# A decoder layer on one core: Wq folded into the keys once per batch, and one row's weight and bias given to GpSimd

## The chip, the cores and the metric

The kernel runs on one core of a Trainium2 chip. It is one launch; its time is the device time in microseconds (us) of that launch. Three runs of the kernel before gave 2634.59, 2635.80 and 2636.12 us. Engines are named as the profile names them: PE is TensorE, PEld its weight loads, DVE is VectorE, ACT is ScalarE, POOL is GpSimd, SP is SyncE, which issues the DMAs.

## The reference, cut to what matters

The input `x` has 2 batches of 2048 rows of 512. A Mamba-like mixer (first phase) is followed by a layer norm; its result is `q` below. The second phase is a cross attention onto 77 context rows of each batch, 16 heads of 64, and then a quantised feed-forward with two layer norms of its own.

```python
def _L0_xattn_ref(q, kv, Wq, Wk, Wv, Wo, bo):
    qh = (q @ Wq).reshape(B, N, 16, 64).transpose(0, 2, 1, 3)
    kh = (kv @ Wk).reshape(B, M, 16, 64).transpose(0, 2, 1, 3)
    vh = (kv @ Wv).reshape(B, M, 16, 64).transpose(0, 2, 1, 3)
    scores = jnp.einsum('bhnd,bhmd->bhnm', qh, kh) * 64 ** (-0.5)
    attn = jax.nn.softmax(scores, axis=-1)
    out = jnp.einsum('bhnm,bhmd->bhnd', attn, vh)
    return out.transpose(0, 2, 1, 3).reshape(B, N, 1024) @ Wo + bo
# feed-forward, on the normalised rows
h = layernorm(x2, ln1_g, ln1_b)             # 512 wide, then quantised to integers
h = bitlinear(h, w1, b1)                    # 2048 wide
h = jax.nn.gelu(h)
h = layernorm(h, ln2_g, ln2_b)              # 2048 wide, then quantised
o = bitlinear(h, w2, b2)                    # 512 wide
```

## The kernel before, in words

**First phase** (`mixer`): 64 iterations, each a pair of heads of one block of 512 rows. Beside them, one piece at a time, it prepares the weights of the second phase: `part`, `part_low`, `part_round` take 48 pieces (16 to sum absolute values of w1 and w2, 16 that split Wq and Wo into a high and a low float16 part, 16 that round w1 and w2). SP stores the split parts to `qo_parts` in DRAM and the rounded ones to `w_whole`. Near its end the first phase makes the keys `KB` (zero-padded pairs of heads, 154 columns for each of 8 pairs and each batch) and the values `V`, both in the tensor `late`.

**Second phase** (`attention_ffn`): the 4096 rows go through as 32 chunks of 128 rows. A turn `m` works on up to seven chunks at once, each at another stage: chunk m is transposed and multiplied by Wq, chunk m-1 goes through softmax, m-2 is multiplied by the values and by Wo, m-3 is normalised and quantised (the row `hx`, 512 wide), m-4 is multiplied by w1 (`hidden`, four groups of 512), goes through Gelu and its mean and variance, m-5 is normalised with `g2`, `n2` (2048 wide) and quantised, m-6 is multiplied by w2, normalised and stored. There are 38 turns. The first 8 are written out (`m` is an int), 24 run in a loop of 3 passes (`Fori`) with 8 turns in each, the last 6 are written out again. In turns 6 to 31 all stages are live: full turns. Every engine works through its part of a turn strictly in the order in which the function `turn` of its block writes it, and waits at semaphores for the others.

PE's order in a full turn (L1587 to L1684): the scores of chunk m-1 (L1592, 8 float32 products of 154 columns), the transposes of `hq` (L1602), the transposes of the probabilities (L1615) in two halves with the w1 products (L1626) between, the transposes of x (L1635), the products with the values (L1645), the transposes of `h2q` (L1658), the product with Wq (the 96 float16 products at L1439 to L1441 with `xhi`, `xlo`, `wqhi`, `wqlo`), the w2 product (L1676), the Wo product (L1439 to L1441 with `ohi`, `olo`).

DVE's order (L1766 to L1902): the row maxima of the scores (L1770), two groups of `hidden` (L1762), the subtraction of the maxima (L1782), two more groups of `hidden`, `xlo` (L1790), `olo` (L1796), the sum of the exponentials (L1803), then a wait for Gelu and the mean `nm` (L1809), `hr` (L1812), statistics of row d (L1814), the maximum of the 2048-wide row (L1817), small steps, the scaling L1837, the normalised row `hx` (L1840, after a power taken by POOL), `nmr` (L1843), `hx` times `g1` (L1846), the output row (L1852), `hx` plus `n1` (L1856), the output's statistics, the maximum of `hx` (L1862), its quantisation to `hq` (L1883), then the sum after Wo (L1889), its statistics and `x2` (L1902, after another power of POOL).

ACT's order (L1690 to L1731): `hqT` (L1693), the four copies of the turned probabilities (L1697), the exponential (L1701), `xhi` (L1704), `ohi` (L1708), Gelu (L1713), `h2T` (L1717), the squares (L1720), `qT` (L1724), the normalisation (L1728), `h2q` (L1731). A table load stands ahead of the exponential and ahead of Gelu.

POOL's order (L1536 to L1568): the 2048-wide row times `g2` and plus `n2` (L1542, L1544), x plus `bo` (L1549), the probabilities times `hr` (L1554), powers (L1534) for rows e, d, f and c, `x2` plus `b2` (L1568).

Of the kernel before, what the change touches and what calls it, by code (L numbers as in the profile page):

```python
# [47 lines left out]
ABS, SPLIT, ROUND = (KD * DF + KF * DM) // PIECE, (KD * DI + KI * DM) // 512, (KD * DF + KF * DM) // PIECE  # L48
# [3 lines left out]
def mixer(nc, x_d, norm_d, winT_d, conv_d, convb_d, dtb_d, alog_d, dskip_d, gnorm_d, woutT_d, cum_d, ecum_d, w_d, x1_d,  # L52
          ctxT_d, wk_d, wv_d, wq_d, wo_d, w1T_d, w2T_d, qo_d, w12_d, late, k127, B, NB):
# [4 lines left out]
    with ctx:  # L58
# [13 lines left out]
        def turned(blk, k):  # L72
# [5 lines left out]
        wp = [sb(f"wp{i}", [P, FILLS, 2, KD, P], F16) for i in range(2)]  # L78
# [69 lines left out]
            "part_in0 part_in1 part_in2 part_act part_dve part_out0 part_out1 abs_full abs_read wstep ctx_in kv_in kv_full kput vput kzero "  # L148
# [72 lines left out]
        def _(sp):  # L221
# [18 lines left out]
            def keep_weights(n):  # L240
                sp.wait_ge(S["lo_cut"], (n + 1) * FILLS)
                sp.dma_start(w_d[n], wp[n % 2][:, :, :, :, :].rearrange("p i s k n -> p (i s k n)")).then_inc(S[f"w_out{n % 2}"], 16)

            def load_weights(m):
                sp.wait_ge(S["pj_full"], (m - 1) * FILLS)
                if m < PAIRS + 2:
                    sp.wait_ge(S[f"w_out{m % 2}"], 16 * PAIRS // 2)
                sp.dma_start(wp[m % 2][:, :, :, :, :].rearrange("p i s k n -> p (i s k n)"), w_d[m % PAIRS]).then_inc(S[f"w_in{m % 2}"], 16)
# [33 lines left out]
            def piece_of(s):  # L282
# [25 lines left out]
            def keep_part(s):  # L308
# [5 lines left out]
                if at < SPLIT:  # L314
                    sp.dma_start(qo_d[at // (SPLIT // 2), :, :, at % (SPLIT // 2), :],
# [26 lines left out]
            for it in range(N):  # L342
                blk, j = it // PAIRS, it % PAIRS
                if it >= PAIRS - 2 and it + 2 < N:
                    load_weights(it + 2)
# [1023 lines left out]
SCALE = HD ** -0.5  # L1369
LAST = 6  # L1370


def attention_ffn(nc, x1_d, qo_d, w12_d, late, k127, bo_d, g1_d, n1_d, b1_d, g2_d, n2_d, b2_d, out_d, B, NB):
# [7 lines left out]
    with ctx:  # L1381
# [6 lines left out]
        wqhi = sb("wqhi", [P, KD, DI], F16)  # L1388
        wqlo = sb("wqlo", [P, KD, DI], F16)
        wohi = sb("wohi", [P, KI, DM], F16)  # L1390
        wolo = sb("wolo", [P, KI, DM], F16)
        w1q = sb("w1q", [P, KD, DF], BF16)
# [15 lines left out]
        hq = sb("hq", [P, DM], BF16)
# [3 lines left out]
        squares = sb("squares", [P, DF], BF16)  # L1412
# [9 lines left out]
        st = {n: sb("st" + n, [P, 4, 6]) for n in "cdef"}  # L1422
# [538 lines left out]
```

## Time and profile before

| what | value |
|---|---|
| median of three runs | 2635.8 us |
| the profiled execution's own time | 2634.43 us |
| its span, first to last instruction | 2632.7 us |
| mean granted TensorE clock | 0.981 |
| PE busy | 2504.6 us, 95% |
| DVE busy | 2175.0 us, 83% |
| ACT busy | 1808.6 us, 69% |
| POOL busy | 1070.3 us, 41% |
| first instruction of the second phase | 1718.6 us |
| first full turn (6), first turn of the end (32), last instruction | 1837.4, 2503.3, 2632.7 us |

Busy is the time in which at least one instruction of the engine was running; PE's matmuls overlap, so a busy PE can still be waited for. A row of the timeline gives start in us, length in us, engine, source line, operation, what it writes and reads, their shapes and how many instructions were merged into the row; in brackets stands the idle time of the engine before it, and what ended it.

### The profile page before, as it was taken

What the parts mean: (1) busy time and instruction counts of PE and PEld (TensorE: products, weight loads), DVE (VectorE), ACT (ScalarE), POOL (GpSimd) and SP (SyncE); (2) the same over time, 40 slices, a digit from 0 to 9 for tenths busy, and PEclk for the clock granted to TensorE, in tenths of its full rate; (3) what the DMA queues carried; (4) which work ended last, traced back from release to release, by engine and by line L of the source; (5) the groups of instructions that cost most, each with busy time, mean ns of one, the idle gap of its engine ahead of it and who ended that gap; (6) DMA issues with size and microseconds to landing.
All of it is one profiled execution on the core that took longest, in us unless ns stands there. A gap on an engine that the chain in (4) does not pass through costs nothing. (4 is left out here: it accounts for less than half of the span.)

```text
span 2632.7 us, 51215 instructions
## 1 busy us (share of the span) xinstructions
PE 2504.6 (95%) x18661; PEld 1594.6 (61%) x18722; DVE 2175.0 (83%) x4011; ACT 1808.6 (69%) x2864; POOL 1070.3 (41%) x1242
## 2 busy tenths in 40 slices
PE   7999999999999999999999999869999999999974
PEld 4555566566566566566566656557767677676742
DVE  7999688888889888888889978527888888888876
ACT  7887587587587687587678657415777677777753
POOL 1223233243332232333333323214766757666763
PEclk9999999999999999999999999989999999999997
DMA  6553343332343343253253243050000000000000
GB/s 189 182 180 108 137 148 132 121 142 99 123 142 116 130 148 129 92 178 131 100 184 145 82 142 114 21 220 13 22 21 22 22 21 22 25 18 25 13 13 16
DMA packets 98970, 255.84 MB, mean 97 GB/s; under 512 B 10400, under 2 KB 40224, under 8 KB 89376
## 3 DMA queue, kind: packets, MB, share of 16 engines
q1 hardware_dynamic: 98720, 252.54, 28.1%
q8 instruction: 153, 2.51, 0.4%
q14 instruction: 97, 0.79, 0.1%
HBM read 214.23 MB, written 38.27 MB: 96 GB/s over the span
## 5 line engine op out<-in xcount | busy, mean ns | idle before, releaser
L986 DVE SCALAR_TENSOR_TENSOR m_xbc<-m_raw,m_cw,m_xbc 128x512 f32<-128x512 f32 x960 | 810.6, 844 | 144.3 <-ACT m_xbc L755 122.9
L212 PE MATMUL m_pj<-m_xs,m_wp 128*128 128x512 f16 x1536 | 584.5, 381 | 5.2 <-ACT m_zb L765 4.0
L213 PE MATMUL m_pj<-m_xs,m_wp 128*128 128x512 f16 x1536 | 583.8, 380 | 0.0
L214 PE MATMUL m_pj<-m_xs,m_wp 128*128 128x512 f16 x1536 | 583.5, 380 | 0.0
L415 POOL COPY m_tails<-m_raw 128x3 f32<-128x3 f32 x320 | 92.1, 288 | 755.2 <-ACT m_xbc L755 754.9
L754 ACT ACTIVATE m_raw<-m_pj 128x512 f32<-128x512 f32 x320 | 188.8, 590 | 188.7 <-PE m_pj L214 188.3
L214 PEld LDWEIGHTS m_pj<-m_xs,m_wp 128*128 128x128 f16 x1536 | 150.7, 98 | 182.5 <-issue 2.2
L212 PEld LDWEIGHTS m_pj<-m_xs,m_wp 128*128 128x128 f16 x1536 | 153.8, 100 | 165.7 <-issue 9.2
L760 ACT ACTIVATE m_xbc<-m_xbc 128x512 f32<-128x512 f32 x320 | 201.0, 628 | 74.8 <-DVE m_xbc L986 73.7
L755 ACT ACTIVATE m_xbc<-m_pj,m_cb,m_cw 128x512 f32<-128x512 f32 x320 | 246.7, 771 | 0.0
L213 PEld LDWEIGHTS m_pj<-m_xs,m_wp 128*128 128x128 f16 x1536 | 150.6, 98 | 152.7 <-issue 1.4
L1439 PE MATMUL a_bank<-a_xhi,a_wqhi 128*128 128x128 f16 x1024 | 179.6, 223 | 9.6 <-DVE a_xlo L1790 9.6
L1440 PE MATMUL a_bank<-a_xlo,a_wqhi 128*128 128x128 f16 x1024 | 179.5, 223 | 0.0
L1441 PE MATMUL a_bank<-a_xhi,a_wqlo 128*128 128x128 f16 x1024 | 179.4, 223 | 0.0
L788 ACT ACTIVATE m_dec<-m_cumB,m_ncum 128x128 f32<-128x128 f32 x512 | 162.1, 390 | 0.7
L1544 POOL TENSOR_TENSOR a_big<-a_big,a_n 128x2048 f32<-128x2048 f32 x32 | 145.5, 4546 | 2.5
L1542 POOL TENSOR_TENSOR a_big<-a_big,a_g 128x2048 f32<-128x2048 f32 x32 | 145.6, 4548 | 0.0
L443 POOL TENSOR_TENSOR m_sqsum<-m_sqsum,m_sq 128x512 f32<-128x512 f32 x56 | 72.0, 1285 | 169.7 <-ACT m_sq L774 169.7
L1676 PE MATMUL a_bank<-a_w2q,a_h2T 128*128 128x512 bf16 x483 | 120.2, 406 | 18.4 <-ACT a_h2T L1717 17.1
L1626 PE MATMUL a_bank<-a_w1q,a_hqT 128*128 128x512 bf16 x480 | 119.6, 392 | 16.8 <-DVE a_big L1762 12.6
L436 POOL TENSOR_TENSOR m_ybuf<-m_xD,m_yi 128x512 f32<-128x512 f32 x64 | 103.6, 1619 | 68.5 <-DVE m_yhl L1132 56.8
L679 PEld LDWEIGHTS m_sc<-m_xbc 128*128 128x128 f32 x1024 | 123.3, 192 | 10.5 <-issue 3.3
(243 smaller groups left out, 5866.2 us busy)
## 6 DMA issues: line engine op xcount, KB each, us to landing
m_wp<-parts SPq DMA_DIRECT2D x56, 1536.0 KB, 8.5
m_cumB<-cums SPq DMA_DIRECT2D x64, 512.0 KB, 3.7
m_ecB<-ecums SPq DMA_DIRECT2D x128, 128.0 KB, 3.0
parts<-m_wp SPq DMA_DIRECT2D x8, 1536.0 KB, 7.9
m_xin<-in_x SPq DMA_DIRECT2D x8, 1024.0 KB, 11.1
m_xr<-in_x SPq DMA_DIRECT2D x8, 1024.0 KB, 7.2
x<-m_xr SPq DMA_DIRECT2D x32, 256.0 KB, 2.0
late<-in_w1T SPq DMA_DIRECT2D x16, 512.0 KB, 5.3
```

Of the source, the lines that this page charges most:

```text
L212: eng.matmul(out, ahi(k), bhi(k), start=(k == 0), stop=False)
L213: eng.matmul(out, ahi(k), blo(k), start=False, stop=False)
L214: mm = eng.matmul(out, alo(k), bhi(k), start=False, stop=(k == n - 1))
L754: act.activation(raw[t % 2][:, CONV - 1:CONV - 1 + T], pj[t % 2][:, :], ACT.Copy, scale=1 / WSCALE)
L755: act.activation(xbc[n % 2][:, t * T:(t + 1) * T], pj[t % 2][:, :], ACT.Identity, scale=cw3[:, ch:ch + 1], bias=cb[:, ch:ch + 1]).then_inc ...
L760: act.activation(xbc[n % 2][:, t * T:(t + 1) * T], xbc[n % 2][:, t * T:(t + 1) * T], ACT.Silu).then_inc(S["silu"], 1)
L788: ins = act.activation(dec[:, h, c * P:(c + 1) * P], cumB[:, h, c * P:(c + 1) * P], ACT.Exp, bias=column("ncum", it, h, c))
L986: dve.scalar_tensor_tensor(out=acc, in0=raw[t % 2][:, k:k + T], scalar=cw[:, ch:ch + 1, k], in1=acc, op0=ALU.mult, op1=ALU.add).then_inc(S ...
L1439: eng.matmul(out, a_hi(k), b_hi(k), start=(k == 0), stop=False)
L1440: eng.matmul(out, a_hi(k), b_lo(k), start=False, stop=False)
L1441: mm = eng.matmul(out, a_lo(k), b_hi(k), start=False, stop=(k == n - 1))
L1542: pool.tensor_tensor(hid, hid, g2[:, :], ALU.mult).then_inc(S["g2_mul"], 1)
```

## The change

In the second phase the scores are q Wq (kv Wk)^T. Before, each chunk's q Wq was computed, then multiplied by the keys. After, Wq is multiplied into the keys once for each batch (`fold`), which gives `kf`, 512 x 1232 for each batch, split into a high and a low float16 part; each chunk's x (also split) is multiplied by it directly, in three groups of 462, 462 and 308 columns, 12 products each. Parts:

1. Wq is no longer split in the first phase: 8 of the 48 pieces go. The raw Wq is loaded at the end of the first phase into the place of the mixer's weights (`wide`).
2. Turn 0: 32 transposes of Wq (`turn_wq`), and in turns 0 and 1 the folding, 24 groups (64 products), each followed by an ACT copy and a DVE subtraction.
3. PE's order in a turn: the scores of chunk m are made in turn m, in the place of the Wq product; the transposes of x come ahead of the w1 products.
4. DVE: all four `hidden` groups, the maxima and `xlo` come ahead of the subtraction of the maxima. ACT: `hqT` after the first copy; the exponential after `ohi`; Gelu after `h2T`; the two copies `qT` are gone.
5. The f1 row (`hx` times `g1`, plus `n1`) is done by POOL in turns 6 to 31 and by DVE in the others; POOL takes power d ahead of power e. In the turns 35 and 36 DVE does the `g2`, `n2` steps.

```diff
-ABS, SPLIT, ROUND = ..., (KD * DI + KI * DM) // 512, ...
+ABS, SPLIT, ROUND = ..., KI * DM // 512, ...
+            sp.wait_ge(S["pj_full"], (N - 1) * FILLS)
+            sp.dma_start(wq[:, 0:KD - 1, :], raw_q[:, 0:KD - 1, :]).then_inc(S["wq_in"], 16)
+            sp.wait_ge(S["pj_full"], N * FILLS)
+            sp.dma_start(wq[:, KD - 1:KD, :], raw_q[:, KD - 1:KD, :]).then_inc(S["wq_in"], 16)
...
+        def on_vector(age, cc):
+            return age is None and cc >= 3
+        def row_on_vector(m):
+            return isinstance(m, int) and (m < LAST or m >= NCH)
...
# POOL
+                if live(3, age, cc):
+                    power("d", m - 3, "dst_", 3)
                 if live(4, age, cc):
                     power("e", m - 4, "est", 2)
-                if live(3, age, cc):
-                    power("d", m - 3, "dst_", 3)
+                if live(3, age, cc) and not row_on_vector(m):
+                    pool.wait_ge(S["dst_"], (m - 3) * CH["dst_"] + 4)
+                    pool.tensor_tensor(hx, hx, g1[:, :], ALU.mult).then_inc(S["dst_"], 1)
+                    pool.wait_ge(S["dst_"], (m - 3) * CH["dst_"] + 5)
+                    pool.tensor_tensor(hx, hx, n1[:, :], ALU.add).then_inc(S["dst_"], 1)
                 if live(6, age, cc):
                     power("f", m - 6, "fst_", 4)
...
# PE
+            def turn_wq():
+                for j in range(KI):
+                    for k in range(KD):
+                        tr = pe.transpose(bank[j][:, k * P:(k + 1) * P], wq[:, k, j * P:(j + 1) * P], ident[:, :])
+                    tr.then_inc(S["wq_T"], 1)
+            def fold(b, k):
+                for gr in range(3):
...
+                    for i, j in enumerate(range(gr * PER_BANK, min(PAIRS, (gr + 1) * PER_BANK))):
+                        mm = pe.matmul(dst[:, i * PW:(i + 1) * PW], wqT[:, j, k * P:(k + 1) * P], KB[:, b, j, :], start=True, stop=True)
+                    mm.then_inc(S["fold_full"], 1)
...
-                if live(1, age, cc):
-                    pe.wait_ge(S["q_put"], 2 * m)
-                    for j in range(PAIRS):
-                        mm = pe.matmul(bank[j // PER_BANK][:, o:o + PW], qT[:, j, :], KB[:, b, j, :], start=True, stop=True)
...
                 if live(0, age, cc):
                     pe.wait_ge(S["xlo"], m + 1)
+                    for gr in range(3):
+                        _, _, w, cols = fold_part(b, 0, gr)
+                        if live(1, age, cc):
+                            pe.wait_ge(S["p_sub"], (m - 1) * 3 + gr + 1)
+                        split_matmul(pe, bank[gr][:, 0:w], lambda k: xhi[:, k, :], lambda k: xlo[:, k, :],
+                                     lambda k: kf[:, b, 0, k, cols], lambda k: kf[:, b, 1, k, cols], KD).then_inc(S["sc_full"], 1)
...
# ACT, after ohi
+                if live(1, age, cc):
+                    act.wait_ge(S["p_sub"], m * 3)
+                    act.activation(pr[...], pr[...], ACT.Exp, scale=SCALE / KSCALE).then_inc(S["p_exp"], 1)
                 if live(6, age, cc):
                     for gr in range(2):
                         act.wait_ge(S["h2_T"], (m - 6) * 2 + gr + 1)
                         act.activation(h2T[:, gr * 1024:(gr + 1) * 1024], bank16[5 + gr], ACT.Copy).then_inc(S["h2T_put"], 1)
                 if live(4, age, cc):
+                    act.wait_ge(S["h1_set"], (m - 4) * 4 + 4)
+                    act.activation(hid, hid, ACT.Gelu, accum_out=gsum[:, :]).then_inc(S["gelu"], 1)
                     act.wait_ge(S["est"], (m - 4) * CH["est"] + 1)
                     act.activation(squares[:, :], hid, ACT.Square, bias=nm[:, 0:1], accum_out=gsq[:, :]).then_inc(S["squared"], 1)
...
# DVE
                 if gelued:
                     hidden(0)
                     hidden(1)
+                if softmax:
+                    for gr in range(3):
+                        h0, nh, src = heads_of(gr)
+                        dve.wait_ge(S["sc_full"], (m - 1) * 3 + gr + 1)
+                        dve.tensor_reduce(hm[:, h0:h0 + nh], src, AX.X, ALU.max).then_inc(S["pstep"], 1)
+                if gelued:
+                    hidden(2)
+                    hidden(3)
...
+                if live(0, age, cc):
+                    dve.wait_ge(S["xhi"], m + 1)
+                    dve.tensor_tensor(xlo[...], bank[7][:, :], xhi[...], ALU.subtract).then_inc(S["xlo"], 1)
...
+                if whole and on_vector(age, cc):
+                    dve.wait_ge(S["h_norm"], m - 5 + 1)
+                    dve.tensor_tensor(hid, hid, g2[:, :], ALU.mult).then_inc(S["g2_mul"], 1)
+                    dve.wait_ge(S["g2_mul"], m - 5 + 1)
+                    dve.tensor_tensor(hid, hid, n2[:, :], ALU.add).then_inc(S["n2_add"], 1)
...
-                if quantised:
+                if quantised and row_on_vector(m):
                     behind("dst_", m - 3, 4)
                     dve.tensor_tensor(hx, hx, g1[:, :], ALU.mult).then_inc(S["dst_"], 1)
...
+                if output:
+                    averaged("f", "fst_", m - 6, 2)
+                    behind("fst_", m - 6, 3)
+                    dve.tensor_scalar(vr["f"][:, :], mv["f"][:, 1:2], EPS, None, ALU.add).then_inc(S["fst_"], 1)
                 if quantised:
                     behind("dst_", m - 3, 6)
                     dve.tensor_reduce(mx[:, 0:1], hx, AX.X, ALU.max, apply_absolute_value=True).then_inc(S["dst_"], 1)
```

## Rows read from the trace of the kernel before

**Rows 1.** Windows: us, busy time of PE, PEld, DVE, ACT, POOL, clock, DMA.
```profile
400.00:450.00 50.00, 50.00 (x366) 30.61 (x364) 45.02 (x88) 38.36 (x70) 15.21 (x29) 1.00 0.31 110
2200.00:2250.00 50.00, 49.73 (x477) 35.97 (x480) 43.60 (x95) 37.26 (x43) 34.04 (x19) 1.00 0.06 22
```

**Rows 2.** Timeline of PE in a full turn.
```profile
2181.95 0.22 PE L1439 MATMUL a_bank<-a_xhi,a_wqhi 128*128 128x128 f16 x1
...
2187.53 3.40 PE L1676 MATMUL a_bank<-a_w2q,a_h2T 128*128 128x512 bf16 x15
...
2195.95 2.27 PE L1592 MATMUL a_bank<-late,a_big 128*128 128x154 f32 x16
...
2201.95 1.89 PE L1626 MATMUL a_bank<-a_w1q,a_hqT 128*128 128x512 bf16 x8
```

**Rows 3.** Timeline of DVE over one full turn.
```profile
2199.57 1.57 DVE L1770 TENSOR_REDUCE a_hm<-a_bank 128x6 f32<-128x462 f32 x3
2201.06 1.40 DVE L1762 SCALAR_TENSOR_TENSOR a_big<-a_bank,a_k,a_b 128x512 f32<-128x512 f32 x2
2202.38 1.56 DVE L1782 TENSOR_TENSOR a_big<-a_bank,a_hm 128x462 f32<-128x462 f32 x3
...
2205.72 0.69 DVE L1790 TENSOR_TENSOR a_xlo<-a_bank,a_xhi 128x512 f16<-128x512 f32 x1 [0.46 <-ACT a_xhi L1704]
...
2210.16 0.15 DVE L1809 TENSOR_SCALAR a_nm<-a_gsum 128x1 f32<-128x1 f32 x1 [1.21 <-ACT a_big L1713]
...
2213.97 0.15 DVE L1831 TENSOR_SCALAR a_vre<-a_gsq 128x1 f32<-128x1 f32 x1 [0.31 <-ACT a_squares L1720]
...
2215.98 0.55 DVE L1840 TENSOR_SCALAR a_big<-a_big,a_mvd,a_rsd 128x512 f32<-128x512 f32 x1 [0.44 <-POOL a_rsd L1534]
...
2219.03 0.67 DVE L1862 TENSOR_REDUCE a_mx<-a_big 128x1 f32<-128x512 f32 x1
...
2224.62 1.57 DVE L1770 TENSOR_REDUCE a_hm<-a_bank 128x6 f32<-128x462 f32 x3
```

**Rows 4.** Timeline of ACT in the same turn.
```profile
2203.97 1.24 ACT L1701 ACTIVATE a_big<-a_big 128x1232 f32<-128x1232 f32 x1
...
2206.83 1.28 ACT L1713 ACT_TABLE_LOAD   x1
2208.12 1.91 ACT L1713 ACTIVATE a_big<-a_big 128x2048 f32<-128x2048 f32 x1
...
2210.03 1.92 ACT L1717 ACTIVATE a_h2T<-a_bank 128x1024 bf16<-128x1024 bf16 x2
```

**Rows 5.** Timeline of POOL in the same turn.
```profile
2209.99 1.27 POOL L1549 TENSOR_TENSOR a_big<-a_big,a_bo 128x512 f32<-128x512 f32 x1
...
2214.20 1.38 POOL L1534 TENSOR_TENSOR a_rse<-a_vre,a_half 128x1 f32<-128x1 f32 x1 [0.73 <-DVE a_vre L1831]
```

**Rows 6.** Timeline of POOL and DVE in the last turns.
```profile
2576.79 4.58 POOL L1542 TENSOR_TENSOR a_big<-a_big,a_g 128x2048 f32<-128x2048 f32 x1
...
2577.13 4.53 DVE L1883 TENSOR_SCALAR a_hq<-a_big 128x512 bf16<-128x512 f32 x1
...
2602.19 4.72 DVE L1898 TENSOR_SCALAR a_ob<-a_ob,a_mvf,a_rsf 128x512 f32<-128x512 f32 x1 [0.66 <-POOL a_rsf L1534]
```

**Rows 7.** Timeline of PE and DVE around three idle times.
```profile
1782.71 0.29 PE L1439 MATMUL a_bank<-a_xhi,a_wqhi 128*128 128x128 f16 x1 [1.80 <-DVE a_xlo L1790]
...
1845.77 1.89 PE L1626 MATMUL a_bank<-a_w1q,a_hqT 128*128 128x512 bf16 x8 [1.54 <-DVE a_big L1762]
...
2304.16 1.57 DVE L1770 TENSOR_REDUCE a_hm<-a_bank 128x6 f32<-128x462 f32 x3 [4.42 <-issue]
```

**Rows 8.** Timeline of PE at the start of the second phase.
```profile
1727.02 1.08 PE L1635 MATMUL a_bank<-a_ident,a_big 128*128 128x128 f32 x4 [13.93 <-DMA a_wqlo<-qo_parts]
...
1755.17 2.34 PE L1592 MATMUL a_bank<-late,a_big 128*128 128x154 f32 x16 [0.78 <-ACT a_big L1724]
...
1837.42 2.26 PE L1592 MATMUL a_bank<-late,a_big 128*128 128x154 f32 x16
```

More of the change, by code:

```diff
@@ L75, in mixer @@
         made = [sc[0], sc[1], psY, sc[0]]
-        wp = [sb(f"wp{i}", [P, FILLS, 2, KD, P], F16) for i in range(2)]
+        each = FILLS * KD * P
+        wp = [wide[:, i * each:(i + 1) * each].bitcast(F16).rearrange("p (i s k n) -> p i s k n", i=FILLS, s=2, k=KD) for i in range(2)]
+        flat_wp = [wide[:, i * each:(i + 1) * each].bitcast(F16) for i in range(2)]
         wdt = sb("wdt", [P, 2, KD, H], F16)
@@ L1369, with attention_ffn @@
 SCALE = HD ** -0.5
+KSCALE = 16.0
+FOLDS = KD * 3
 LAST = 6
[L1373 removed]
+def attention_ffn(nc, x1_d, o_d, w12_d, wide, late, k127, bo_d, g1_d, n1_d, b1_d, g2_d, n2_d, b2_d, out_d, B, NB):
     assert B == 2
@@ L1537, in turn @@
                 c = cc % NC
-                if live(5, age, cc):
+                if live(5, age, cc) and not on_vector(age, cc):
                     hid = h1[:, (cc - 5) % 2, :]
@@ L1636, in turn @@
                     tr.then_inc(S["xT"], 1)
+                if live(4, age, cc):
+                    pe.wait_ge(S["hqT_put"], m - 4 + 1)
+                    if not isinstance(m, int) or m >= 7:
+                        pe.wait_ge(S["fst_"], (m - 7) * CH["fst_"] + 1)
+                    first_product(0)
+                    first_product(1)
+                if live(2, age, cc):
+                    turn_p(2)
+                    turn_p(3)
+                if live(4, age, cc):
+                    first_product(2)
+                    first_product(3)
+                if isinstance(m, int) and m == 0:
+                    fold(0, KD - 1)
+                if isinstance(m, int) and m == 1:
+                    fold(1, 1)
                 if live(2, age, cc):
@@ L1740, in behind, with fold_low @@
                 dve.wait_ge(S[chain], ch * CH[chain] + at)
+            def fold_low(b, k):
+                for gr in range(3):
+                    g, made, w, cols = fold_part(b, k, gr)
+                    dve.wait_ge(S["fold_hi"], g + 1)
+                    dve.scalar_tensor_tensor(out=kf[:, b, 1, k, cols], in0=made[:, 0:w], scalar=KSCALE, in1=kf[:, b, 0, k, cols],
+                                             op0=ALU.mult, op1=ALU.subtract).then_inc(S["fold_lo"], 1)
             def averaged(name, chain, ch, first):
@@ L1775, in turn @@
                     hidden(1)
+                if softmax:
+                    for gr in range(3):
+                        h0, nh, src = heads_of(gr)
[4 more added lines that the diff above has]
+                    hidden(3)
+                if second:
+                    fold_low(1, 0)
+                if live(0, age, cc):
+                    dve.wait_ge(S["xhi"], m + 1)
+                    dve.tensor_tensor(xlo[:, :, :].rearrange("p k t -> p (k t)"), bank[7][:, :],
+                                      xhi[:, :, :].rearrange("p k t -> p (k t)"), ALU.subtract).then_inc(S["xlo"], 1)
+                if first:
+                    fold_low(0, KD - 1)
                 if softmax:
```

264 lines of the change are left out of this document (144 added, 120 removed).

## The prediction, made before the changed kernel was run

> **What bounds the kernel now.** I read the windows by stage first, then the timelines of one full turn on PE, DVE, ACT and POOL side by side, then the turns at both ends. In the first phase PE is busy in all 50.00 of 50 us while DVE and ACT are not [rows 1]: PE sets the pace there, and work taken from the others gives nothing back. In the second phase PE shows 49.73 of 50 us [rows 1], which invites the reading that PE is the bound there too. The timeline of DVE says otherwise. A full turn is 25.05 us long (2199.57 to 2224.62, [rows 3]), and it can be summed without PE:
>
> - From the end of `x2` (2199.5) DVE does maxima, two groups of `hidden` and the subtractions and is through at 2203.94 [rows 3]; the exponential starts at 2203.97 [rows 4].
> - ACT then goes on without an idle moment: exponential, `xhi`, `ohi`, table load at 2206.83, Gelu at 2208.12 to 2209.94, with some 0.15 for its sum [rows 4]. DVE waits for it 1.21 us, and `nm` starts at 2210.16 [rows 3]. That is 10.59 us from 2199.57.
> - `nm` to `hx` is 5.82 us (with waits of 0.31 and 0.44), `hx` to the maximum of `hx` 3.05, from there to the next turn's first maximum 5.59 [rows 3]. The sum is 25.05.
>
> So two things are close to binding at once: a loop through DVE, ACT and POOL, which closes at 25.05, and PE, which just fits into it. What an edit is worth depends on both.
>
> **PE's part of a full turn.** The Wq product runs from 2181.95 to 2187.3, 5.4 us; the scores from 2195.95 to about 2198.05, 2.1 us [rows 2]. They go. In their place come 36 float16 products over 3 x 4 x (462 + 462 + 308) = 14,784 columns. Eight w1 products of 512 columns take about 1.73 us (1.89 less the tail of the last) [rows 2], 0.42 ns a column; so 6.25 us. PE's work falls by 1.2 us, to 23.85. The moved transposes and products are the same ones.
>
> **The loop in the changed order.** I add the same pieces in the new order, from the end of `x2`:
>
> - DVE: four groups of `hidden` (1.32 for two, [rows 3]), maxima 1.49, `xlo` 0.61, subtractions 1.56: 6.3 us until the exponential may start, against 4.4. ACT's table load stands after `ohi`, which waits for the value products; these end near 4.2, so the table load ends near 6.4: no later. I take 6.45.
> - ACT (lengths less the 0.1 by which the next one starts before a row's end): exponential 1.14, then `h2T` 1.81 (new ahead of Gelu), table load 1.29, Gelu 2.04 [rows 4]: `nm` at 12.7 instead of 10.6, +2.1. In that time DVE has only `olo` and a sum to do, and idles some 3.7 us: nothing that DVE has behind `nm` can go ahead, since it works in order.
> - `nm` to `hx`: power d is now taken first and the squares are long ready, so the waits of 0.31 and 0.44 [rows 3] go: -0.75.
> - `hx` to its maximum: DVE gives up two operations of 0.60 us. POOL takes 1.27 for such a 512-wide operation [rows 5]. 0.55 + 1.27 + 1.27 and three hand-overs of 0.05 to 0.09 make 3.3, against 3.05. DVE's `nmr`, the output row and its statistics (about 1.8 us) lie beside it, so it waits about 1.1. Power e stands ahead of `g1` in POOL's queue. Before, it took 1.38 us beside L1837 [rows 5]; it may run into `hx`, up to 0.4 more. I take +0.3.
> - The last piece loses the 0.22 of the statistics that moved ahead.
>
> The sum is 25.05 + 2.1 - 0.75 + 0.3 - 0.22 = 26.5 us, bounds 26.2 and 26.8. That the row left DVE saves 1.2 us of its work, and costs a little time. PE, with 23.85, has 2.3 us idle in each turn, just before the transposes of `hq`, for which it now waits.
>
> **The clock.** Before, full turns run at a granted clock of 1.00 [rows 1], 2.4 GHz. Idle times of this size are seen at other places: after 1.80 us of idle PE the small products ran at 1.2 GHz (0.29 us instead of 0.22), after 1.54 us eight products of 512 columns kept full speed (1.89 us) [rows 7]. A new idle time of 2.3 us lies above both. Where the clock falls to 1.2 GHz, the w1 products double from 3.5 to 7 us and delay the later groups of `hidden` and with them the whole loop. I work that delay out as 1.4 us (the first group has 1.1 us in hand, the last is 1.4 us late). It also fills the idle time, so that the next turn may be spared. Bounds 0 and 1.5; I take it in a third of the turns, +0.5: 27.0 us a turn.
>
> 26 full turns (6 to 31) at +1.95 are +50.7. A stall of DVE of 4.42 us at a border of the loop [rows 7] stands in both kernels (two of them); PE's catching up after them is now covered, -2.
>
> **Start of the second phase**, turns 0 to 5. Away: PE's wait for the parts of Wq (it starts at 1727.02 after 13.93 us idle, [rows 8], and the phase's first instruction is at 1718.6, the constants that PE needs take about 1 more), -7.3. Added: 32 transposes, at 1.08 us for four [rows 8] 8.6, at full clock 4.3; 64 products of the fold at 2.1 / 8 [rows 2], 16.8, with copies on ACT and DVE that keep pace. Back: shorter turns, 6 x 1.2 at most, less what DVE doesn't allow, -4; and in turns 0 and 1, where PE sits idle and runs its Wq products at 1.2 GHz (turn 1 ends at 1755.17, turn 5 at 1837.42, [rows 8]), about -10. Sum +4, bounds -5 and +14.
>
> **The last six turns.** No Wq product runs there. Gelu behind `h2T` costs 2 to 3 us in two turns that don't wait for POOL anyway. Against it: `hq` took 4.53 and an output row 4.72 while POOL ran the 2048-wide row beside them [rows 6]; an operation of that width, `hx`, takes 0.55 alone [rows 3]. In turns 35 and 36 these POOL operations go: some 8 back, and DVE's own two operations (about four times 0.60, twice, 4.8 a turn) replace 9.2 of POOL's. Net -5, bounds -9 and +1.
>
> The Trainium skill (SBUF — State Buffer, section "SBUF: two separate sides") has a rule for this: VectorE in a two-port mode and GpSimd hold one port pair each for a whole instruction and shut the other out. The trace agrees, with the 4.53 us of [rows 6]. By the rule, `nmr` or the output's variance could be held up to 2.6 us behind POOL's two new operations; but `nm`, as small, took 0.15 us beside POOL's L1549 [rows 3, 5], so my sum has no such term. With it on `nmr` the turn would be up to 29 us.
>
> **First phase.** Eight pieces fewer on ACT and DVE beside a full PE [rows 1]: 0. SP's two piece loads come ahead of weights that are used an iteration later: 0 to +2. The load of Wq at the end is queued behind nothing that PE waits for, 0.
>
> **Sum.** 50.7 - 2 + 4 - 5 = +47.7 on the profiled execution's 2634.4 (span 2632.7 and 1.7 around it): 2682. The median of the runs lies 1.4 above the profiled execution: 2683.
>
> **Rivals.**
>
> 1. PE sets the turn. It would if my loop held slack that the trace hides, as if DVE could be ready by 23.85 us. Then 26 x -1.2 = -31, with +4, -5 and -2: 2602. For it: PE's 49.73 of 50. Against it: DVE's pieces sum to 25.05 by themselves, and the change adds to them. 0.10.
> 2. The loop grows less than I sum, to 25.0 to 25.4 (the wait for Gelu partly taken back by the waits behind it): 2633 to 2642. Against it: every piece between is back to back. 0.05.
> 3. The clock falls in nearly every full turn, or small DVE operations are held by POOL: 28.3 us a turn and more, +85: 2720. For it: [rows 7]. Against it: a slower PE has less idle time. 0.13.
> 4. Forecast, 26.2 to 28.0 us a turn: 0.72, from 2660 to 2710.
>
> The range reaches from 2650 to 2722. What a measurement can tell from no change is 0.2%, 5 us. Rival 1 gives faster 0.11; rival 2 is shared, same 0.03; slower 0.86.
>
> **What would show it.** Right: full turns of 26.2 to 28 us; DVE waiting 3 to 4 us for Gelu ahead of `nm`, and about 1 us for POOL's second operation ahead of the maximum of `hx`; PE's transposes of `hq` released by DVE after some 2 us idle; PE busy at 88 to 92% of a full turn; a granted clock of 0.85 to 1.00 there; the first full turn starting 0 to 14 us later than 1837. Wrong: turns below 25 us with PE without a wait (rival 1), a wait for Gelu under 2 us (rival 2), or the clock at 0.8 or `nmr` longer than 1 us (rival 3).

## The result: 2.4% slower, and the profile of the changed kernel

| | before | changed |
|---|---|---|
| median of the runs | 2635.2 us (4 runs) | 2696.9 us (4 runs, 2692.0 to 2702.9) |
| ratio, 95% interval | | 1.0237 [1.0217, 1.0256] |
| span of the profiled execution | 2632.7 us | 2693.3 us |
| mean granted TensorE clock | 0.981 | 0.978 |
| turn with DVE's `x2` to the next one, away from the loop's borders | 25.05 us, all | 26.9 to 28.2 us, mean 27.47 |
| turns 8, 16, 24, the first of a pass of the loop | 25.15, 30.40, 31.84 us | 33.53, 35.77, 35.66 us |

The spans differ by 60.6 us. I split them at DVE's last operation on `x2` in turns 5 and 31, which both traces have:

| stretch | before, us | changed, us | difference |
|---|---|---|---|
| first phase, to the second phase's first instruction | 1718.6 | 1712.7 | -5.9 |
| from there to `x2` of turn 5 | 124.2 | 122.7 | -1.5 |
| turns 6 to 31 | 663.6 | 736.9 | +73.3 |
| of these the 23 turns away from the borders | 576.2 | 631.9 | +55.7 |
| of these the 3 border turns | 87.4 | 105.0 | +17.6 |
| the rest, turns 32 to 37 | 126.3 | 121.1 | -5.2 |

The windows of the changed kernel, as in [rows 1], the first in the same stretch, the second with a border of the loop in it:

```profile
2200.00:2250.00 50.00, 43.87 (x302) 26.69 (x305) 37.38 (x79) 34.74 (x37) 35.19 (x20) 0.97 0.07 22
2100.00:2150.00 50.00, 38.17 (x220) 21.41 (x222) 33.08 (x75) 27.35 (x29) 27.85 (x18) 0.88 0.07 23
```

PE is busy 43.87 us where it was busy 49.73, DVE and ACT are emptier than before too, POOL is fuller by 1.15 us and far from full: nothing is saturated. Such a stretch is a chain of waits, and only the timelines say which. First DVE over one turn of the changed kernel (compare [rows 3]):

```profile
2207.26 1.41 DVE L1872 SCALAR_TENSOR_TENSOR a_big<-a_bank,late,a_b 128x512 f32<-128x512 f32 x2
...
2211.98 1.56 DVE L1910 TENSOR_TENSOR a_big<-a_bank,a_hm 128x462 f32<-128x462 f32 x3
...
2215.09 1.44 DVE L1925 TENSOR_REDUCE a_hs<-a_big 128x16 f32<-128x1232 f32 x1 [0.35 <-ACT a_big L1814]
2220.23 0.15 DVE L1931 TENSOR_SCALAR late<-late 128x1 f32<-128x1 f32 x1 [3.71 <-ACT a_big L1826]
...
2225.50 0.54 DVE L1970 TENSOR_SCALAR a_big<-a_big,late 128x512 f32<-128x512 f32 x1
...
2228.78 0.69 DVE L1996 TENSOR_REDUCE late<-a_big 128x1 f32<-128x512 f32 x1 [0.70 <-POOL a_big L1594]
...
2230.60 0.43 DVE L2012 TENSOR_SCALAR late<-a_big 128x512 bf16<-128x512 f32 x1
```

The row with 3.71 us is `nm`, the mean behind Gelu: DVE stands still that long, where it stood 1.21 before. It comes 12.97 us after the turn's first `hidden`; `hx` is at 2225.50, its maximum, after 0.70 us of waiting for POOL, at 2228.78, and the end of the chain, `hq`, at 2230.60. Then ACT, POOL and PE in the same turn (compare [rows 4, 5, 2]):

```profile
2213.82 1.23 ACT L1814 ACTIVATE a_big<-a_big 128x1232 f32<-128x1232 f32 x1
2214.96 1.92 ACT L1821 ACTIVATE a_h2T<-a_bank 128x1024 bf16<-128x1024 bf16 x2
2216.90 1.28 ACT L1826 ACT_TABLE_LOAD   x1
2218.19 1.91 ACT L1826 ACTIVATE a_big<-a_big 128x2048 f32<-128x2048 f32 x1
...
2226.12 1.28 POOL L1592 TENSOR_TENSOR a_big<-a_big,a_g 128x512 f32<-128x512 f32 x1 [0.50 <-DVE a_big L1970]
2227.48 1.27 POOL L1594 TENSOR_TENSOR a_big<-a_big,a_n 128x512 f32<-128x512 f32 x1
...
2208.07 1.90 PE L1664 MATMUL a_bank<-wide,a_hqT 128*128 128x512 bf16 x8 [0.17 <-DVE a_big L1872]
...
2231.08 0.61 PE L1679 MATMUL a_bank<-a_ident,late 128*128 128x128 bf16 x4 [2.89 <-DVE late L2012]
```

Exponential, `h2T`, table load and Gelu run back to back, Gelu last; PE then stands idle 2.89 us ahead of the transposes of `hq`, which DVE makes last. What the clock does after such a pause is one row, the same w1 products in another turn, where seven of them took 3.05 us (seven at full speed: 1.67 us in the last row). The pause ahead of them was 2.71 us, and the granted clock from 2148.6 to 2152.0 us was 0.50:

```profile
2147.55 0.40 PE L1679 MATMUL a_bank<-a_ident,late 128*128 128x128 bf16 x4 [2.71 <-DVE late L2012]
2149.22 3.05 PE L1664 MATMUL a_bank<-wide,a_hqT 128*128 128x512 bf16 x7 [0.22 <-issue]
...
2205.36 1.67 PE L1664 MATMUL a_bank<-wide,a_hqT 128*128 128x512 bf16 x7
```

And the border at turn 16, on PE, DVE and SP:

```profile
2112.23 0.38 PE L1679 MATMUL a_bank<-a_ident,late 128*128 128x128 bf16 x4 [2.70 <-DVE late L2012]
2118.70 1.11 PE L1690 MATMUL a_bank<-a_ident,a_big 128*128 128x128 f32 x4 [5.64 <-DMA a_big<-x]
...
2121.56 0.75 DVE L1872 SCALAR_TENSOR_TENSOR a_big<-a_bank,late,a_b 128x512 f32<-128x512 f32 x1 [6.55 <-PE a_bank L1664]
...
2114.06 0.33 SPq L1543 DMA_DIRECT2D out<-a_ob  x1
2114.99 0.95 SPq L1530 DMA_DIRECT2D a_big<-x  x2
```

At the top of a pass SP issues the load of x behind a store (2114.99). The transposes of x, L1690, now stand ahead of the w1 products, so PE waits 5.64 us for this load, and `hidden`, which needs the products, waits 6.55. At turns 8 and 24 PE waits 4.84 and 5.82 us for it. Before, the w1 products lay over the load, and the transposes of x at the same border waited for nothing:

```profile
2100.13 3.50 PE L1626 MATMUL a_bank<-a_w1q,a_hqT 128*128 128x512 bf16 x8 [3.70 <-DVE a_big L1762]
2103.46 0.60 PE L1635 MATMUL a_bank<-a_ident,a_big 128*128 128x128 f32 x4
```

### The profile page after: what moved, and what is told of

Its sections match the earlier page's. It is cut to its first block and busy times, and to the rows that moved or that the text cites. A ratio compares the mean times of both kernels' runs of the same rounds, so it can differ in the third digit from the quotient of the medians.

```text
span 2693.3 us, 46647 instructions
## 1 busy us (share of the span) xinstructions
PE 2493.8 (93%) x16389; PEld 1491.7 (55%) x16450; DVE 2166.2 (80%) x3983; ACT 1796.6 (67%) x2820; POOL 1125.8 (42%) x1290
## 3 DMA queue, kind: packets, MB, share of 16 engines
q1 hardware_dynamic: 95648, 248.35, 26.9%
## 5 line engine op out<-in xcount | busy, mean ns | idle before, releaser
L993 DVE SCALAR_TENSOR_TENSOR m_xbc<-m_raw,m_cw,m_xbc 128x512 f32<-128x512 f32 x960 | 810.3, 844 | 142.3 <-ACT m_xbc L762 121.1
L214 PE MATMUL m_pj<-m_xs,wide 128*128 128x512 f16 x1536 | 583.4, 380 | 0.9 <-ACT m_xbc L762 0.9
L215 PE MATMUL m_pj<-m_xs,wide 128*128 128x512 f16 x1536 | 582.7, 379 | 0.0
L216 PE MATMUL m_pj<-m_xs,wide 128*128 128x512 f16 x1536 | 582.6, 379 | 0.0
L216 PEld LDWEIGHTS m_pj<-m_xs,wide 128*128 128x128 f16 x1536 | 150.4, 98 | 181.8 <-issue 0.8
L214 PEld LDWEIGHTS m_pj<-m_xs,wide 128*128 128x128 f16 x1536 | 153.4, 100 | 160.9 <-issue 7.9
L215 PEld LDWEIGHTS m_pj<-m_xs,wide 128*128 128x128 f16 x1536 | 150.4, 98 | 152.1 <-issue 0.6
L1563 POOL TENSOR_TENSOR late<-late,a_half 128x1 f32<-128x1 f32 x128 | 110.1, 1087 | 210.5 <-DVE late L2024 130.2
L1830 ACT ACTIVATE a_big<-a_big,late 128x2048 f32<-128x2048 f32 x32 | 67.0, 2094 | 119.2 <-DVE late L1973 119.2
L1573 POOL TENSOR_TENSOR a_big<-a_big,a_n 128x2048 f32<-128x2048 f32 x30 | 136.0, 4534 | 2.4
L1571 POOL TENSOR_TENSOR a_big<-a_big,a_g 128x2048 f32<-128x2048 f32 x30 | 136.1, 4536 | 0.0
L1664 PE MATMUL a_bank<-wide,a_hqT 128*128 128x512 bf16 x480 | 127.6, 411 | 9.0 <-issue 3.8
L1451 PE MATMUL a_bank<-a_kf,a_xhi 128*128 128x462 f16 (+1 forms) x384 | 129.2, 336 | 3.9 <-DVE a_big L1910 2.7
L1453 PE MATMUL a_bank<-a_kf,a_xlo 128*128 128x462 f16 (+1 forms) x384 | 129.2, 336 | 0.0
L1583 POOL TENSOR_TENSOR a_big<-a_big,a_hr 128x1232 f32<-128x1232 f32 x32 | 72.0, 2249 | 136.8 <-DVE a_hr L1934 136.8
```

What stands on the lines that cost most here:

```text
L214: eng.matmul(out, ahi(k), bhi(k), start=(k == 0), stop=False)
L215: eng.matmul(out, ahi(k), blo(k), start=False, stop=False)
L216: mm = eng.matmul(out, alo(k), bhi(k), start=False, stop=(k == n - 1))
L993: dve.scalar_tensor_tensor(out=acc, in0=raw[t % 2][:, k:k + T], scalar=cw[:, ch:ch + 1, k], in1=acc, op0=ALU.mult, op1=ALU.add).then_inc(S ...
L1563: pool.tensor_tensor(rs[name][:, :], vr[name][:, :], half[:, :], ALU.pow).then_inc(S["pw_" + name], 1)
L1571: pool.tensor_tensor(hid, hid, g2[:, :], ALU.mult).then_inc(S["g2_mul"], 1)
```

## The experiments

Each kernel was timed in three rounds beside the kernel before. The ratio is to the kernel before; "turn" is the mean of the 23 turns away from the borders, in one profiled execution of each kernel, and "borders" are turns 8, 16 and 24 there. Kernels 6 and 9 are edits of the kernel before, all others of the changed kernel.

| kernel | median, us | ratio, 95% interval | turn, us | borders, us |
|---|---|---|---|---|
| changed | 2696.9 | 1.0237 [1.0217, 1.0256] | 27.47 | 33.5, 35.8, 35.7 |
| 1 Gelu ahead of `h2T` | 2638.0 | 1.0008 [0.9999, 1.0018] | 25.31 | 31.9, 33.7, 34.1 |
| 2 row on DVE | 2711.6 | 1.0289 [1.0272, 1.0307] | 28.10 | 33.7, 34.8, 35.0 |
| 3 x behind w1, all turns | 2689.7 | 1.0204 [1.0187, 1.0221] | 27.59 | 29.7, 33.2, 32.9 |
| 4 pause filled | 2686.3 | 1.0196 [1.0178, 1.0214] | 26.94 | 33.7, 35.6, 33.7 |
| 5 SP's loads back | 2701.2 | 1.0249 [1.0232, 1.0266] | 27.41 | 33.7, 34.0, 35.5 |
| 6 before, Gelu behind `h2T` | 2677.0 | 1.0153 [1.0136, 1.0170] | 26.54 | 26.7, 33.0, 32.8 |
| 7 DVE's order | 2625.0 | 0.9957 [0.9940, 0.9973] | 25.21 | 30.8, 32.2, 32.2 |
| 8 first best | 2599.8 | 0.9857 [0.9841, 0.9874] | 24.64 | 26.0, 28.8, 28.6 |
| 9 before, DVE's order | 2633.2 | 0.9988 [0.9978, 0.9997] | 25.05 | 25.2, 30.7, 30.7 |
| 10 best | 2596.2 | 0.9853 [0.9837, 0.9870] | 24.44 | 25.8, 28.6, 28.4 |
| 11 x behind w1, borders alone | 2680.6 | 1.0173 [1.0156, 1.0190] | 27.26 | 27.6, 33.1, 31.7 |

**1. Gelu back in its place.**

```diff
+                if live(4, age, cc):          # ACT, behind the exponential
+                    act.wait_ge(S["h1_set"], (m - 4) * 4 + 4)
+                    act.activation(hid, hid, ACT.Gelu, ...)
                 if live(6, age, cc):
                     for gr in range(2):
                         ... h2T ...
```

> The changed kernel with one thing undone: Gelu stands ahead of the two copies that fill h2T on ScalarE again. Theory (the wait of VectorE for Gelu sets the full turn): the mean of a sum of Gelu starts 1.9 us earlier in each turn, the full turn falls from 26.9 us to 25.0 to 25.4 us, the second product of the feed-forward part waits about 1 us for h2T, TensorE's idle time ahead of the transposes of hq falls from 2.9 to about 1 us, and with it the low clock goes from most full turns: 2640 us, range 2630 to 2650. Rival (the weight and bias row on GpSimd or the changed order on TensorE sets the turn): the turn stays above 26.4 us and the time above 2680 us.

2638.0 us, turns of 25.29. DVE's wait for Gelu and PE's waits in a turn of this kernel:

```profile
2218.43 0.15 DVE L1932 TENSOR_SCALAR late<-late 128x1 f32<-128x1 f32 x1 [1.88 <-ACT a_big L1822]
...
2220.50 3.40 PE L1755 MATMUL a_bank<-a_w2q,a_h2T 128*128 128x512 bf16 x15 [1.35 <-ACT a_h2T L1826]
2230.91 1.67 PE L1664 MATMUL a_bank<-wide,a_hqT 128*128 128x512 bf16 x7 [0.28 <-ACT a_hqT L1796]
```

One exchange on ACT takes back 59 of the 62 us. The wait fell by 1.83 us, the turn by 1.6; PE's long pause is gone, and with it the low clock away from the borders.

**6. The same edit alone, in the kernel before.**

> The kernel before with one part of the change alone: Gelu stands behind the two copies that fill h2T on ScalarE. Theory (the place of Gelu on ScalarE is the loss, whatever the products are): VectorE waits 3 to 4 us for Gelu, the full turn rises from 25.05 us to 26.2 to 27.2 us, and the time to 2662 to 2692. Rival (the loss needs the new order of TensorE or the row on GpSimd as well): the turn stays below 25.6 us and the time below 2650.

```profile
2209.72 0.15 DVE L1809 TENSOR_SCALAR a_nm<-a_gsum 128x1 f32<-128x1 f32 x1 [3.10 <-ACT a_big L1717]
```

The turn is 26.54 us, +1.49, with the old products, the old PE order and the row on DVE. The place of Gelu alone costs 41.8 of the 61.7 us; what it lacks is in the main the low clock and the load of x at the borders. The wait went from 1.21 to 3.10 us, the turn rose by less, as the waits of 0.31 behind it went. PE's longest pause in the turns of this kernel is 1.5 us, and no turn away from a border shows a low clock.

**2. The f1 row on DVE in every turn** (`row_on_vector` returns True).

> The changed kernel with the weight and bias of the f1 row applied by VectorE in every turn. Theory (these two operations cost and bring next to nothing in their place): VectorE's own two of 0.60 us stand where it waited 0.70 us for GpSimd; the maximum of hx comes 0 to 0.4 us later, so the time is between the changed kernel's and 10 us more. Rival (the hand-over to GpSimd and back is a part of the loss): the turn falls by 0.5 us or more and the time by 13 us or more.

The expectation missed: +14.7 us. The shortest turns are 27.35 to 27.40, so 0.45 more in each, and more of them carry a low clock. From `hx` to its maximum:

```profile
2235.13 0.55 DVE L1970 TENSOR_SCALAR a_big<-a_big,late 128x512 f32<-128x512 f32 x1
...
2235.88 0.68 DVE L1976 TENSOR_TENSOR a_big<-a_big,a_g 128x512 f32<-128x512 f32 x1
2236.47 0.75 DVE L1982 SCALAR_TENSOR_TENSOR a_ob<-a_bank,late 128x512 f32<-128x512 f32 x1
2237.13 0.68 DVE L1986 TENSOR_TENSOR a_big<-a_big,a_n 128x512 f32<-128x512 f32 x1
2237.73 0.69 DVE L1989 BATCH_NORM_STATS2 late<-a_ob 128x6 f32<-128x512 f32 x1
...
2238.90 0.69 DVE L1996 TENSOR_REDUCE late<-a_big 128x1 f32<-128x512 f32 x1
```

3.77 us, against 3.28 with the row on POOL. So in the changed kernel this part of the change is a gain of half a microsecond a turn: DVE does the output row and its average while POOL does the two operations. I had counted it as a cost.

**3 and 11. The transposes of x behind the w1 products**, in every turn, and in the first turn of each pass alone:

```diff
-                if live(0, age, cc):
+                if live(0, age, cc) and not (age == LAST and cc == 0):
                     ... transposes of x ...
...
                 if live(4, age, cc):
                     first_product(2)
                     first_product(3)
+                if live(0, age, cc) and age == LAST and cc == 0:
+                    ... transposes of x; ACT's xhi behind put_p(3) ...
```

> The changed kernel with the transposes of x put back behind all of the first products of the feed-forward part on TensorE, and the copy xhi on ScalarE moved back with them. Theory (at the three borders of the loop TensorE stands still for the load of x, 5.6 us each): the turns at the borders fall from 33.5 to 35.8 us to 27 to 30 us, the other turns stay at 26.9 to 28.2 us, and the time falls by 12 to 24 us, to 2673 to 2685. Rival (the long turns at the borders come from the low clock or from a load or a store that is late anyway): the time changes by less than 5 us.

> The changed kernel with the transposes of x behind the first products in the first turn of each pass of the loop alone (with the copy xhi on ScalarE), all other turns as they are. Theory (of the borders' extra time, 6.6, 8.9 and 8.7 us over a turn of 26.9, the load of x is what the new place adds, and some 4 us of VectorE's own standing still at the jump of the loop is left at two of the three): the borders take 27 to 29, 31 to 33 and 31 to 33 us, the other turns stay at 26.9 to 28.2, and the time falls by 8 to 16 us. Rival (the low clock behind a border, or the store ahead of the load, sets it): the borders shrink by less than 1.5 us each, the time by less than 4 us.

Kernel 3 missed its expectation: 7.2 us less instead of 12 to 24, with the borders of turns 16 and 24 at 33.2 and 32.9 us instead of 27 to 30. Kernel 11: 16.4 us less, at the upper end of what was expected. The profiled executions differ by 15.0 us: the borders fall by 5.9, 2.7 and 3.9 us, together 12.5, the other turns by 5.0 (7 of them above 27.8 us instead of 11), and the second phase's first turns come 2.2 us later. Why the second and third fall by less than the load's wait shows in DVE's first row of turn 16 there:

```profile
2114.51 1.41 DVE L1884 SCALAR_TENSOR_TENSOR a_big<-a_bank,late,a_b 128x512 f32<-128x512 f32 x2 [4.17 <-issue]
```

With PE's wait gone, DVE stands still 4.17 us by itself. That is the stall of [rows 7]; in the changed kernel it lay beside the wait for x, and the longer of the two was shown. It appears where the loop jumps back (turns 16 and 24), not where it is entered (turn 8, where kernel 11 has 27.64 us). The Trainium skill (Runtime: NRT & Kernel Launch, section "Instruction fetch mechanics") says that a taken branch to a target that is not among the pages already fetched makes the engine wait for a fetch; the place of the stall agrees, and no run here shows the fetch itself. Kernel 3 gains 9.2 us at the borders, but its shortest turns rise from 26.9 to 27.34: the value products and `ohi` come behind the transposes of x, so the exponential is 0.44 us later (DVE waits 0.79 instead of 0.35 for it).

**4. The pause filled**: eight products of 512 columns ahead of the wait for `hq`.

```diff
+                    if not isinstance(m, int):
+                        for i in range(8):
+                            pe.matmul(bank[6][:, :], hqT[:, 0:P], w1q[:, 0, 0:512], start=True, stop=True)
                     pe.wait_ge(S["hq_set"], m - 4 + 1)
```

> The changed kernel with eight further products of 512 columns in each turn of the loop, of data that is at hand into a bank that is free, in TensorE's idle time ahead of the transposes of hq; their result is used nowhere. Theory (the turns above 26.9 us are those in which the clock fell after TensorE stood idle 2.9 us): no turn of the loop but those at its borders shows a low clock, the turns are all 26.9 to 27.0 us, the idle time is about 1 us, and the time falls by 10 to 18 us. Rival (the turns above 26.9 us have another cause): the turns keep their spread and the time stays or rises by up to 10 us.

```profile
2224.21 1.89 PE L1679 MATMUL a_bank<-wide,a_hqT 128*128 128x512 bf16 x7
2227.26 0.40 PE L1682 MATMUL a_bank<-a_ident,late 128*128 128x128 bf16 x4 [1.17 <-DVE late L2015]
```

PE's pause is down to 1.17 us here (0.97 in the turn before). All 23 turns are 26.9 to 27.1 us; in the changed kernel 11 of them took 27.8 to 28.3 us. So the clock costs 0.5 us a turn on the mean (27.47 less 26.94), and work that serves nothing made the kernel 10.6 us faster.

**5. SP's two loads back behind the stores.**

> The changed kernel with SyncE's loads of the first two weight pieces back in their old place in the first phase, behind the stores of x and the spread of the decays, instead of ahead of them. Theory (the changed kernel's first phase is 5.9 us shorter because ScalarE no longer waits for the first piece at 285.75 us with the next zb queued behind it): TensorE shows an idle time of about 4 us near 284 us again, the second phase begins 4 to 7 us later, and the time is 4 to 7 us more. Rival (the gain comes from the eight pieces fewer or from the shared buffer): the first phase keeps its length within 1 us.

The gain of the first phase is a story of its own. SP, ACT and PE of the kernel before:

```profile
280.81 1.53 SPq L306 DMA_DIRECT2D late<-in_w1T  x3
...
285.75 1.06 ACT L834 ACTIVATE late<-late 128x1024 bf16<-128x1024 f32 x1 [23.10 <-DMA late<-in_w1T]
...
287.44 0.58 PE L212 MATMUL m_pj<-m_xs,m_wp 128*128 128x512 f16 x1 [3.99 <-ACT m_zb L765]
...
288.67 0.63 PE L212 MATMUL m_pj<-m_xs,m_wp 128*128 128x512 f16 x1
...
291.08 0.38 PE L212 MATMUL m_pj<-m_xs,m_wp 128*128 128x512 f16 x1
```

the changed kernel:

```profile
262.56 1.04 ACT L841 ACTIVATE late<-late 128x1024 bf16<-128x1024 f32 x1
```

and kernel 5:

```profile
287.98 1.06 ACT L841 ACTIVATE late<-late 128x1024 bf16<-128x1024 f32 x1 [23.61 <-DMA late<-in_w1T]
...
289.67 0.39 PE L214 MATMUL m_pj<-m_xs,wide 128*128 128x512 f16 x1 [4.50 <-ACT m_zb L772]
```

Before, the first piece's load was issued at 280.81, ACT stood 23.10 us in front of its piece, `zb` was queued behind it, and PE ran dry once, for 3.99 us. With the load ahead, ACT does the piece at 262.56. With it back, all three rows are back. PE's pause costs more than its length: the products behind it ran at a granted clock of 0.50 until 290.9 us, 0.63 us each instead of 0.38. The second phase begins at 1718.6 us in the kernel before and at 1720.7 to 1721.0 in kernels 5, 6 and 9, which load late as it does, and at 1712.7 to 1714.9 in the changed kernel and the eight others made from it: about 6 us. The medians of the changed kernel and kernel 5 differ by 4.3 us, with runs that overlap (2692.0 to 2702.9 and 2700.2 to 2704.1); it is the rows and the start of the second phase that show the cause.

**7. DVE's order**, ACT as in the changed kernel: work that lacks nothing goes ahead of the wait for Gelu.

```diff
                 hs (sum of the exponentials)
-                nm (waits for Gelu)
                 hr; statistics of row d
-                maximum of the hidden row; averages; reciprocals; rounding of the hidden row
-                hx (waits for power d)
+                average and variance d; maximum of the hidden row
+                nm (waits for Gelu)
+                reciprocals; hx; rounding of the hidden row
```

> The changed kernel with ScalarE left as it is and VectorE's order changed: the reciprocal of the sums, the statistics of the f1 row and the 2048-wide maximum stand ahead of the wait for Gelu, the normalised row hx ahead of the rounding of the hidden row. Theory (in the 3.7 us in which VectorE waits for Gelu it can do work that has all that it needs): the wait for Gelu falls below 0.5 us, hx comes 2 us earlier against the end of x2, and the turn is 24.6 to 25.2 us: 2625 to 2645 us. Rival (GpSimd's second row operation n2, which the maximum needs, comes too late, or TensorE's idle time is needed anyway): VectorE's wait only moves to the maximum, and the turn stays above 26 us.

2625.0 us; the turn is 25.04 in most. There is no wait for Gelu any more, but DVE now waits for POOL in front of the maximum of `hx`:

```profile
2222.69 0.69 DVE L1994 TENSOR_REDUCE late<-a_big 128x1 f32<-128x512 f32 x1 [1.24 <-POOL a_big L1594]
```

**8 and 10. A version that beats both kernels**: 7, the row on DVE in every turn with the maximum ahead of the average of the output row, and the border edit of 11. Kernel 10 also exchanges ACT's last two operations.

```diff
+                if live(5, age, cc):
+                    act.wait_ge(S["qst"], (m - 5) * CH["qst"] + 6)
+                    if live(4, age, cc):
+                        act.wait_ge(S["squared"], m - 4 + 1)
+                    act.activation(h2q[:, :], h1[:, (cc - 5) % 2, :], ACT.Copy, bias=-MAGIC).then_inc(S["h2_set"], 1)
                 if live(4, age, cc):
                     act.wait_ge(S["est"], (m - 4) * CH["est"] + 3)
                     act.activation(hid, hid, ACT.Identity, scale=rs["e"][:, 0:1], bias=nmr[:, 0:1]).then_inc(S["h_norm"], 1)
-                if live(5, age, cc):
-                    ...
```

> As the run before it, and with the f1 row's weight and bias on VectorE in every turn (its maximum ahead of the statistics of the output row), and in the first turn of each pass of the loop the transposes of x behind the first products. Theory: VectorE has 22.4 us of work a turn and no wait for Gelu or GpSimd, so TensorE with 23.85 us of work sets the turn: 24.0 to 24.7 us, no low clock in the turns between borders, borders of 26 to 30 us; 2598 to 2618 us, faster than both kernels. Rival (the loop through VectorE and ScalarE still closes last): 24.8 us and more, 2622 us and more.

> The best kernel so far with ScalarE's last two operations of a turn exchanged: the copy to h2q (ready first) ahead of the normalisation of the hidden row, for which ScalarE waited 2.3 us. Theory (TensorE's 0.7 to 1.1 us of waiting for hqT a turn is ScalarE being late with that copy): the wait goes, TensorE sets the turn at 23.9 to 24.3 us, and the time is 2583 to 2595 us. Rival (the loop through VectorE closes last, ScalarE only beside it): the turn stays at 24.4 us and more, the time within 4 us of 2600.

2599.8 and 2596.2 us, 1.4 and 1.5% faster than the kernel before. The edits that kernel 8 adds to kernel 7 were not tried one by one on it; together the borders give 11.9 us and the other turns 13.1. Kernel 10 lies 1 us above its expectation and inside its rival's time (within 4 us of 2600), and the intervals of kernels 8 and 10 overlap, so the time doesn't decide between the two. The trace says more: PE's wait for `hqT`, 0.66 us in the row of kernel 8 below, is gone in kernel 10, and PE is busy in 49.44 of 50 us, which leaves 0.3 us a turn to any other limit. Kernel 10's turns are 24.26 to 24.35 us in most, with a few of 24.5 and 24.7. The row of kernel 8 and the window of kernel 10:

```profile
2187.63 1.67 PE L1664 MATMUL a_bank<-wide,a_hqT 128*128 128x512 bf16 x7 [0.66 <-ACT a_hqT L1804]
...
2150.00:2200.00 50.00, 49.44 (x336) 28.46 (x335) 45.19 (x96) 37.08 (x40) 33.60 (x19) 1.00 0.07 22
```

**9. The same DVE order in the kernel before**, with POOL's power d ahead of power e as in the changed kernel.

> The kernel before, with its own products and its own place of Gelu, and VectorE's order changed as in the best kernel so far (the maximum of the hidden row ahead of the mean of Gelu, hx ahead of the rounding of the hidden row). Theory (the new product order is what makes room: TensorE has about 25.0 us of work a turn in the kernel before and 23.85 in the changed one): VectorE gains slack but the turn stays at 24.8 to 25.1 us; 2625 to 2640 us. Rival (VectorE's order alone is worth what the best kernel shows): the turn falls to 24.6 us or less, 2620 us or less.

```profile
2150.00:2200.00 50.00, 49.97 (x482) 35.95 (x480) 43.84 (x95) 37.47 (x43) 33.53 (x18) 1.00 0.07 23
...
2197.05 0.69 DVE L1887 SCALAR_TENSOR_TENSOR a_big<-a_bank,a_big 128x512 f32<-128x512 f32 x1 [0.65 <-PE a_bank L1441]
```

The turn stays at 25.05 with PE busy 49.97 of 50 us, DVE has no wait for Gelu and now waits 0.65 us for PE's Wo product; the time is within 0.2% of the kernel before. So the kernel before had two limits at the same 25.05 us: PE, and the loop through DVE and ACT. The folded products lower one (kernel 1, at 25.3 us a turn, has PE busy 46.73 of 50 us), DVE's order the other, and each alone brings little or, with Gelu's new place, a loss.

## Why the forecast held, and where its terms were off

The time, 2696.9, lies 14 us above the forecast of 2683 and inside its range; the mechanism is the one forecast (rival 4's 26.2 to 28.0 us a turn: 27.47). Term by term:

| term | forecast | measured |
|---|---|---|
| `nm` after the turn's first DVE operation | 12.7 us | 12.97 us |
| `nm` to `hx` | 5.07 (5.82 - 0.75) | 5.27 |
| `hx` to its maximum | 3.35 (3.05 + 0.3) | 3.28 |
| the rest of the turn | 5.37 | 5.38 |
| turn without the clock | 26.5 | 26.9 |
| the clock | +0.5 | +0.57 |
| loop borders (three) | -2 over a turn's usual growth | +17.6 - 3 x 2.42 = +10.3 over it |
| start of the second phase | +4 | -1.5 |
| last six turns | -5 | -5.2 |
| first phase | 0 to +2 | -5.9 |

- **Held.** The gate is Gelu behind `h2T`: DVE's wait of 3.71 us (forecast 3.7), shown from both sides by kernels 1 and 6. Also held: PE's new pause, 2.7 to 3.0 us (forecast 2.3), and the low clock in 11 of 23 turns (forecast a third), shown by kernel 4. The last six turns: `hq` takes 0.43 us there, where it took 4.53 [rows 6]. Rival 1 (PE sets the turn) fell; it became true only once DVE's order was changed (kernel 10). The part of rival 3 with the small operations fell too: `nmr` took 0.21 us, but it started at 2225.95, ahead of POOL's L1592 at 2226.12, and so was not put to the test; the variance of the output row started at 2227.93, inside POOL's L1594, and took 0.15.
- **Failed: the borders.** "PE's catching up after them is now covered, -2". The sentence that failed ahead of it is "The moved transposes and products are the same ones": the same work, but the transposes of x were moved ahead of the products that covered a load. 4.84, 5.64 and 5.82 us of PE's time at the three borders came of it. I asked of the moved step what it costs, not what it waits for. Kernel 11 shows the load as the cause, and that DVE's own stall of 4.17 us hides a part of it at two of three borders.
- **Failed: the first phase.** "0 to +2" for SP's two loads had the wrong sign. The loads delay weights that are used an iteration later, which was right and cost nothing; what I didn't ask is who waited for the loads themselves. ACT's 23.10 us in front of one piece stands in the trace of before.
- **Mis-sized: the row on POOL.** I set +0.3 us against the kernel before, and 3.28 against 3.05 is +0.23; but I read it as what giving the row to POOL costs. The right comparison for that was the changed order of DVE, in which the output row's average also stands ahead of the maximum: 3.77 us with the row on DVE (kernel 2), 3.28 on POOL.
- **Mis-sized: the start.** 1.6 us longer to the first `x2`, 3.1 us shorter over the turns 3 to 5. The transposes of Wq took 6.0 us (forecast 4.3 to 8.6), and the granted clock in this stretch rose from 0.80 to 0.95. The sum was dominated by terms of 10 to 17 us against each other; its bounds of -5 to +14 held.
- **Two signs missed.** PE was busy 87.7% of the window, where 88 to 92% was given, and the full turns began 7.4 us earlier than before (by `x2` of turn 5), where 0 to 14 us later was given: the first phase and the start together had the wrong sign.

These errors had both signs. The 23 turns took 55.7 us more than before, where the forecast has 23 x 1.95 = 44.9: 10.8 over. The borders took 17.6, where it has 3 x 1.95 - 2 = 3.9: 13.7 over. The first phase is 5.9 under, the start 5.5, the end 0.2. The sum of these is 12.9, the difference between 60.6 and 47.7: a time that close to the forecast owes something to errors that cancel.

## What to carry to other kernels

When an edit moves a step, ask three things of it: what it now waits for (a load that other work used to cover), who was waiting for it before, and what is queued behind it on its engine; its length alone says little. When an engine waits in order, the cheapest repair can be the consumer's order and not the late producer. Here DVE had 3.3 us of work (0.25, 0.64, 0.17 and 2.26) that needed nothing from Gelu and stood behind a wait of 3.7, and moving it (kernel 7, 2625.0 us) gave more than bringing Gelu forward (kernel 1, 2638.0). And where two limits lie at the same time a turn (PE 49.97 of 50 us and a loop that closes at 25.05), lowering one alone shows next to nothing (kernel 9: 0.1%); test each with the other lowered.

## What the runs showed of the hardware

- A pause of 2.7 to 3.0 us on PE, nearly the same in every turn, was followed by the 1.2 GHz level in 11 of 23 turns, of the same code; pauses of 1.0 to 1.2 us (kernel 4) and 1.35 to 1.5 us (kernels 1 and 6) in none. Filling the pause with products that serve nothing paid.
- DVE stands still 3.9 to 4.4 us, released by nothing that the profile shows, where the loop jumps back. It was there in the kernel before and in kernels 3, 6 and 8 to 11, and it can lie unseen beside another wait. What it is was not tested.
- One load that was issued late cost a saturated PE some 6 us (a pause of 3.99 and the low clock behind it), through an engine that is idle a quarter of the time [rows 1]: what was late was not its work but its order.
